# The inverse square roots of the second graph layer's norms: ten VectorE instructions instead of one GpSimd power

## The chip, the cores and the metric

The kernel runs on one core of one Trainium2 chip. TensorE multiplies matrices, VectorE and ScalarE work elementwise, GpSimd does so too and also builds the descriptors of indirect DMAs (gathers and scatters), and SyncE issues plain DMAs and DMA transposes. The engines run side by side, each through its own queue in order, and wait for each other by semaphores. The metric is the device time of one execution in microseconds (us): the median over runs, lower is better.

## The reference, cut to what matters

`x` has 128 graphs of 64 nodes with 128 features. Four layers are added to it in turn, each on a layer norm of `x`:

```python
def _layernorm(x, axis=-1, eps=1e-05):
    m = jnp.mean(x, axis=axis, keepdims=True)
    v = jnp.var(x, axis=axis, keepdims=True)
    return (x - m) / jnp.sqrt(v + eps)

x = x + _L0_gnn_ref(_layernorm(x), adj, ...)   # attention over neighbours
x = x + _L0_ffn_ref(_layernorm(x), ...)        # a shared expert, and the best 2 of 8 experts, weighted
x = x + _L1_gnn_ref(_layernorm(x), adj, ...)   # convolution over neighbours, gated, elu
x = x + _L1_ffn_ref(_layernorm(x), ...)        # the best 2 of 8 experts, unweighted
```

The change is about the last two norms: the factor 1/sqrt(v + eps) of each token, ahead of the second graph layer and ahead of the second expert layer.

## The kernel before, in words

The 8192 tokens are 16 blocks of 512 tokens, a block being four tiles (C = 4) of 128 tokens on the partitions. `X` keeps all of them in SBUF in float32.

The expert layers need all tokens of a group of three to five blocks (GROUPS, line 32) before they can run. The tokens' normalised rows, split into a high and a low half in float16, are scattered by GpSimd to DRAM (`xs`, line 699), sorted by expert; SyncE loads them back transposed (`xs_t`, line 590); TensorE multiplies them with the first weights into `ps_h` (lines 1241 to 1243), ScalarE applies Gelu (`hid`, line 804), TensorE multiplies with the second weights into `ps_y` (line 1281), ScalarE copies it out (`ysb`, line 809), SyncE stores it (`ys`, line 650). From there GpSimd gathers, for each token, its two experts' rows (`gy`, line 714), and VectorE adds them to `X` (combine, line 917, in the first expert layer; lines 1120 and 1122 in the second). One scatter or gather moves 128 tokens for one of the two experts, so a block has eight of each in each expert layer.

The order of all queues comes from one plan of 46 beats (`plan`). A beat has ten slots, up to 16 scatters and gathers, and some units of expert work. A block of kind A (first graph layer and the norm behind it) or C (second graph layer and the norm behind it) starts in a beat and takes four, its four parts. Tables tell in which slot of which part each step stands on each engine: PE_AT, ACT_AT, DVE_AT, POOL_AT, SP_AT (lines 44 to 63). `order` walks the beats and slots and gives each engine its steps in that order. The jobs of GpSimd are spread over the slots of the beat. So an engine in one beat works on up to four blocks.

A block of kind C goes like this. In part 0 VectorE combines (slot 0), takes the statistics of the norm (`stats_b`, slot 1: bn_stats, bn_aggr and the variance plus 1e-5 into `var_b`, line 853). GpSimd raises it to the power -0.5 (`rstd_b`, slot 2, line 689, into `rs_b`) with an array `neg_half` as second operand. VectorE normalises (`norm_b`, slot 4, line 858, into `xn_b`), ScalarE copies the high half (`xhl_b`, line 748), VectorE subtracts for the low half (line 864), SyncE transposes (`tr_b`). In part 1 TensorE has the products with the three graph weights and the adjacency, ScalarE and VectorE the gate and the mix. In part 2 VectorE adds the elu (lines 947 and 950) and takes the statistics of the second norm (`stats_g`, slot 2), GpSimd takes the power (`rstd_g`, slot 3, into `rs_g`), VectorE normalises (`norm_g`, slot 6) into `xn_f`. In part 3 TensorE makes the logits (lines 1192 to 1194), and three beats behind the last block's start the group is routed: `top_two` chooses experts, `ranks` (line 1205) and `give_slots` turn them into row numbers `slot_u` (line 1035), on which the group's scatters wait.

Some waits matter here. GpSimd's queue has the powers between the scatters and gathers, in the order of the plan. A gather waits until VectorE has combined the block two gathers before it (`gy` has two buffers), and the first gather of a group until all its results are stored (`ys_stored`). VectorE's `normalised` waits for the power by the semaphore `rstd`, and all that VectorE has behind it waits too. The small operations of VectorE that depend on each other have a semaphore wait between them each.

## Time and profile before

| | |
|---|---|
| median of 3 runs | 1009.8 us (1009.24 to 1017.43) |
| the profiled execution's own time | 1017.1 us |
| its span in the trace | 1015.2 us |
| mean granted clock of TensorE in it | 0.875 |
| busy: TensorE (PE) | 778.3 us, 77% |
| busy: VectorE (DVE) | 478.8 us, 47% |
| busy: ScalarE (ACT) | 416.6 us, 41% |
| busy: GpSimd (POOL) | 594.2 us, 59% |

In the rows further down, PE is TensorE's products and PEld its weight loads, DVE is VectorE, ACT ScalarE, POOL GpSimd, SP SyncE. A row of a timeline starts with the time from the span's start and the duration in us; "x4" merges four instructions; what stands in brackets is how long the engine idled before it and what ended the idle time ("issue" is nothing that the profile shows). `out<-in` are the program's names, L689 is line 689. A GpSimd DMA row lasts until its descriptors are built, not until the data has landed. Where a window cuts a merged row, the row shows the part inside.

### The profile page before, as it was taken

The page shows a single profiled execution, that of the slowest core. Times are in us where ns is not written, and L with a number is a line of the kernel's source. Part 1 is how long each engine was busy: PE and PEld are TensorE (multiplying, and loading weights), DVE is VectorE, ACT ScalarE, POOL GpSimd, SP SyncE. Part 2 cuts the span into 40 slices and gives each one's busy share as a digit, 9 for nine tenths or more (in the row PEclk, how much of TensorE's full clock was granted, in tenths as well). Part 3 has the DMA queues.
Part 4 walks back from the last instruction along what each step waited for, and adds up shares of the span by engine and source line. Part 5 has one row for each costly group of instructions (what it writes and reads, how often), then busy time and mean ns, then how long its engine had stood idle before and what let it go on. Part 6 is the DMA issues. An engine that isn't in the chain of part 4 may idle for free.

```text
span 1015.2 us, 23019 instructions
## 1 busy us (share of the span) xinstructions
PE 778.3 (77%) x7786; PEld 674.0 (66%) x7786; DVE 478.8 (47%) x1814; ACT 416.6 (41%) x704; POOL 594.2 (59%) x617
## 2 busy tenths in 40 slices
PE   6974777999999999799898798879609978108700
PEld 2342565899999998699888787878609867107700
DVE  3283976574454753656556445656463332201111
ACT  1131533555555555456555445547414633003300
POOL 2000265037550377748761877667778777777775
PEclk9695988999999999899999999879859979658955
DMA  3257256444553243446664366369438688337722
GB/s 90 85 144 211 71 145 140 106 113 117 111 99 60 56 106 103 94 95 116 121 132 92 96 124 117 97 111 208 118 78 172 158 175 158 101 76 155 186 72 72
DMA packets 252032, 118.75 MB, mean 117 GB/s; under 512 B 163173, under 2 KB 241034, under 8 KB 251927
## 3 DMA queue, kind: packets, MB, share of 16 engines
q1 hardware_dynamic: 235542, 83.71, 39.2%
q0 software_dynamic: 16384, 33.59, 12.5%
q8 instruction: 73, 1.20, 0.5%
q14 instruction: 33, 0.26, 0.1%
HBM read 32.30 MB, written 51.38 MB: 82 GB/s over the span
## 4 chain that ended last, share of the span: by engine, by line
POOL 36%; issue 11%; PE 8%; DVE 2%; DMA 2%; ACT 1%; POOLq 0%; SPq 0%; ACTq 0%
POOL gy L714 20%; POOL xs L699 14%; PE ps_y L1281 4%; POOL rs_b L689 1%; POOL rs_g L689 1%; PE ps_h L1241 1%; DMA xs_t<-xs 1%; PE ps_h L1243 1%; PE ps_h L1242 1%; DMA gy<-ys,slot_u 1%; DMA ys<-ysb 0%; PE ps_y L1272 0%; PE ps_s L1205 0%; DMA xs<-xhl,slot_u 0%; DVE X L917 0%
## 5 line engine op out<-in xcount | busy, mean ns | idle before, releaser
L714 POOL DMA_INDIRECT gy<-ys,slot_u x256 | 253.1, 989 | 124.5 <-issue 74.1
L699 POOL DMA_INDIRECT xs<-xhl,slot_u x256 | 257.8, 1007 | 76.4 <-issue 75.3
L804 ACT ACTIVATE hid<-ps_h 128x512 f32<-128x512 f32 x304 | 178.2, 596 | 286.5 <-PE ps_h L1243 212.9
L1281 PE MATMUL ps_y<-w2p,hid 128*128 x1280 | 181.7, 288 | 2.1 <-ACT hid L804 2.1
L1281 PEld LDWEIGHTS ps_y<-w2p,hid 128*128 128x128 f32 x1280 | 161.5, 197 | 10.4 <-issue 2.5
L1241 PE MATMUL ps_h<-xs_t,w1p_h 128*128 128x128 f16 x640 | 120.4, 223 | 21.7 <-ACT hid L804 16.4
L1241 PE MATMUL ps_h<-xs_t,w_h 128*128 128x128 f16 x320 | 66.4, 237 | 89.9 <-DMA xs_t<-xs 87.7
L1242 PE MATMUL ps_h<-xs_t,w1p_h 128*128 128x128 f16 x640 | 120.3, 223 | 0.0
L1243 PE MATMUL ps_h<-xs_t,w1p_l 128*128 128x128 f16 x640 | 120.3, 223 | 0.0
L1281 PE MATMUL ps_y<-w,hid 128*128 x640 | 94.4, 295 | 2.4 <-ACT hid L804 2.4
L1241 PEld LDWEIGHTS ps_h<-xs_t,w_h 128*128 x320 | 33.7, 105 | 92.8 <-issue 91.8
L1281 PEld LDWEIGHTS ps_y<-w,hid 128*128 128x128 f32 x640 | 81.5, 201 | 7.4 <-issue 3.1
L1120 DVE SCALAR_TENSOR_TENSOR X<-X,gy 128x512 f32<-128x512 f32 x16 | 11.1, 691 | 148.2 <-DMA gy<-ys,slot_u 148.2
L1241 PEld LDWEIGHTS ps_h<-xs_t,w1p_h 128*128 x640 | 63.7, 100 | 25.2 <-issue 23.6
L689 POOL TENSOR_TENSOR rs_a<-var_a,neg_half 128x4 f32<-128x4 f32 x16 | 16.3, 1021 | 99.6 <-DVE var_a L853 99.4
L1281 PE MATMUL ps_y<-w2s,hid 128*128 128x128 f32 x512 | 73.6, 289 | 0.0
L858 DVE TENSOR_SCALAR xn_b<-X,mv_b,rs_b 128x127 f32<-128x127 f32 x64 | 19.6, 370 | 112.5 <-POOL rs_b L689 112.5
L689 POOL TENSOR_TENSOR rs_f<-var_f,neg_half 128x4 f32<-128x4 f32 x16 | 16.9, 1056 | 90.8 <-DVE var_f L853 90.6
L1281 PEld LDWEIGHTS ps_y<-w2s,hid 128*128 128x128 f32 x512 | 66.0, 198 | 4.3 <-issue 0.6
L1242 PE MATMUL ps_h<-xs_t,w_h 128*128 128x128 f16 x320 | 66.3, 236 | 0.0
L809 ACT ACTIVATE ysb<-ps_y 128x512 f32<-128x512 f32 x80 | 47.7, 596 | 45.1 <-PE ps_y L1281 41.8
L1243 PE MATMUL ps_h<-xs_t,w_l 128*128 128x128 f16 x320 | 66.1, 236 | 0.0
(221 smaller groups left out, 1638.9 us busy)
## 6 DMA issues: line engine op xcount, KB each, us to landing
ys<-ysb SPq DMA_DIRECT2D x80, 256.0 KB
xs<-adj_b SPq DMA_DIRECT2D x9, 1024.0 KB, 6.0
X<-in_x SPq DMA_DIRECT2D x16, 256.0 KB, 3.3
xs<-xhl,slot_u POOLq DMA_INDIRECT x256, 2.2
gy<-ys,slot_u POOLq DMA_INDIRECT x256
result<-X SPq DMA_DIRECT2D x16, 256.0 KB
adj_a<-in_adj SPq DMA_DIRECT2D x16, 128.0 KB, 2.3
adj_b<-in_adj SPq DMA_DIRECT2D x32, 64.0 KB
```

The lines of the kernel that those rows point to most:

```text
L689: pool.tensor_tensor(ln.rs[:], ln.var[:], neg_half[:, 0:C], ALU.pow).then_inc(ln.rstd, 1)
L699: pool.indirect_dma_start(xs_d[r % XS], bass.IndirectOffsetOnAxis(ap=slot_u[:, r, k, j:j + 1], axis=0), xhl_of(layer, START[layer, g] + j ...
L714: pool.indirect_dma_start(gy[:, n % 2, k, c, :], None, ys_d[layer, GROUP_OF[layer][b]], bass.IndirectOffsetOnAxis(ap=slot_u[:, r, k, c0 + ...
L804: act.activation(hid[b % 4][:], ps_h[b % 3][:], ACT.Gelu, scale=1.0 / WSCALE).then_inc(gelu, 1)
L809: act.activation(ysb[:, f % 3], ps_y[b % 2][:], ACT.Copy).then_inc(y_out, 1)
L858: ins = dve.tensor_scalar(dst[:, c, 0:n], src[:, c, 0:n], ln.mv[:, c, 0:1], ln.rs[:, c:c + 1], ALU.subtract, ALU.mult)
L1120: dve.scalar_tensor_tensor(xb, xb, -1.0, gy[:, n % 2, 0], ALU.add, ALU.add).then_inc(e_add, 1)
L1241: pe.matmul(h[:, t], wh, xs[:, 0, t], start=True, stop=False)
L1242: pe.matmul(h[:, t], wh, xs[:, 1, t], start=False, stop=False)
L1243: ins = pe.matmul(h[:, t], wl, xs[:, 0, t], start=False, stop=True)
L1281: ins = pe.matmul(o, hid[q % 4][:, t], w, start=False, stop=last, skip_group_check=True)
```

## The change

GpSimd's steps `rstd_b` and `rstd_g` go away. VectorE calls a new function `inverse_root` directly behind `stats_b` and behind `stats_g`. It takes the bits of the variance as an integer, halves them, subtracts from the constant 0x5f3759df, and so has a first guess of 1/sqrt; then one step of third order (lines 865 to 873 of the changed kernel) and one of second (lines 875 to 879). These are ten instructions on 128x4 elements, each waiting for the one before it by a semaphore. The norms of kind A keep GpSimd's power.

```diff
 POOL_AT = {
     "A": ({"rstd_a": 0}, {}, {"rstd_f": 5}, {}),
-    "C": ({"rstd_b": 2}, {}, {"rstd_g": 3}, {}),
+    "C": ({}, {}, {}, {}),
 }
...
+        STATS, ROOT = 2 * C + 1, 9
+        root_t = sb("root_t", [P, 2, C])
...
-                if name == "rstd_b":
-                    rstd(b, ln_b)
-                if name == "rstd_g":
-                    rstd(b, ln_g)
...
+            def inverse_root(b, ln):
+
+                def done(i):
+                    dve.wait_ge(ln.roots, ROOT * b + i)
+
+                t, p = root_t[:, 0], root_t[:, 1]
+                dve.wait_ge(ln.stats, STATS * (b + 1))
+                dve.tensor_scalar(t.bitcast(I32), ln.var[:].bitcast(I32), 1, None, ALU.arith_shift_right).then_inc(ln.roots, 1)
+                done(1)
+                dve.tensor_scalar(ln.rs[:].bitcast(I32), t.bitcast(I32), -1.0, MAGIC, ALU.mult, ALU.add).then_inc(ln.roots, 1)
+                done(2)
+                dve.tensor_tensor(t, ln.rs[:], ln.rs[:], ALU.mult).then_inc(ln.roots, 1)
+                done(3)
+                dve.tensor_tensor(t, t, ln.var[:], ALU.mult).then_inc(ln.roots, 1)
+                done(4)
+                dve.tensor_scalar(p, t, 0.375, -1.25, ALU.mult, ALU.add).then_inc(ln.roots, 1)
+                done(5)
+                dve.tensor_tensor(p, p, t, ALU.mult).then_inc(ln.roots, 1)
+                done(6)
+                dve.scalar_tensor_tensor(ln.rs[:], p, 1.875, ln.rs[:], ALU.add, ALU.mult).then_inc(ln.roots, 1)
+                done(7)
+                dve.scalar_tensor_tensor(t, ln.rs[:], -0.5, ln.rs[:], ALU.mult, ALU.mult).then_inc(ln.roots, 1)
+                done(8)
+                dve.tensor_tensor(t, t, ln.var[:], ALU.mult).then_inc(ln.roots, 1)
+                done(9)
+                dve.scalar_tensor_tensor(ln.rs[:], t, 1.5, ln.rs[:], ALU.add, ALU.mult).then_inc(ln.rstd, 1)
...
                     stats(b, X[:, cols_of(b), :], ln_b)
+                    inverse_root(b, ln_b)
...
                     stats(b, X[:, cols_of(b), :], ln_g)
+                    inverse_root(b, ln_g)
```

On GpSimd, in the beats in which blocks 7 to 10 of the second graph layer are gathered, the queue before is this; `gy<-ys_2` is a gather from the third group's results, `xs<-xhl` a scatter:

```order
L689 TENSOR_TENSOR rs_g<-var_g,neg_half 128x4
L714 DMA gy<-ys_2,slot_u 128x128 x15
L689 TENSOR_TENSOR rs_b<-var_b,neg_half 128x4
L714 DMA gy<-ys_2,slot_u 128x128
L689 TENSOR_TENSOR rs_g<-var_g,neg_half 128x4
L714 DMA gy<-ys_2,slot_u 128x128 x3
L699 DMA xs<-xhl,slot_u 6144x256 x8
L714 DMA gy<-ys_2,slot_u 128x128 x4
L689 TENSOR_TENSOR rs_b<-var_b,neg_half 128x4
L714 DMA gy<-ys_2,slot_u 128x128 x4
```

and now, from the same gathers on (line 717 was 714, line 702 was 699):

```order
L717 DMA gy<-ys_2,slot_u 128x128 x24
L702 DMA xs<-xhl,slot_u 6144x256 x8
L717 DMA gy<-ys_2,slot_u 128x128 x8
L702 DMA xs<-xhl,slot_u 6144x256 x8
L717 DMA gy<-ys_2,slot_u 128x128 x8
```

Nothing is left between the DMAs, whose own order is the same.

On VectorE, in block 7's first beat, the queue before has the statistics of the two norms (block 7's first, block 6's second), then the norm:

```order
L853 TENSOR_SCALAR var_b<-mv_b 128x4
L847 BN_STATS st_g<-X 128x6 x4
L849 MEMSET carrier 128x1
L851 BN_AGGR mv_g<-st_g 128x2 x4
L853 TENSOR_SCALAR var_g<-mv_g 128x4
L858 TENSOR_SCALAR xn_b<-X,mv_b,rs_b 128x127 x4
L958 TENSOR_SCALAR lg<-ps_s 128x32
```

and now, from the same variance on (line 852 was 853):

```order
L852 TENSOR_SCALAR var_b<-mv_b 128x4
L861 TENSOR_SCALAR root_t<-var_b 128x4
L863 TENSOR_SCALAR rs_b<-root_t 128x4
L865 TENSOR_TENSOR root_t<-rs_b 128x4
L867 TENSOR_TENSOR root_t<-root_t,var_b 128x4
L869 TENSOR_SCALAR root_t<-root_t 128x4
L871 TENSOR_TENSOR root_t<-root_t 128x4
L873 SCALAR_TENSOR_TENSOR rs_b<-root_t,rs_b 128x4
L875 SCALAR_TENSOR_TENSOR root_t<-rs_b 128x4
L877 TENSOR_TENSOR root_t<-root_t,var_b 128x4
L879 SCALAR_TENSOR_TENSOR rs_b<-root_t,rs_b 128x4
L846 BN_STATS st_g<-X 128x6 x4
```

The same ten stand behind `var_g` too, so that both roots are ahead of the norm of block 7.

## Rows read from the trace of the kernel before

**Rows 1.** Chain that ended last, whole run, shares by line
```profile
by line: POOL gy L714 19.6%; POOL xs L699 14.4%; issue 11.3%; PE ps_y L1281 3.6%; POOL rs_b L689 1.2%; POOL rs_g L689 1.0%; PE ps_h L1241 0.9%; DMA xs_t<-xs 0.8%; PE ps_h L1243 0.7%; PE ps_h L1242 0.7%; DMA gy<-ys,slot_u 0.6%; DMA ys<-ysb 0
```

**Rows 2.** Windows, the powers alone (L689): stretch, length, POOL busy (count), clock, DMA, GB/s
```profile
424.00:549.60 125.60, 9.37 (x9) 0.96 0.60 110
553.30:655.80 102.50, 8.35 (x8) 0.94 0.50 109
665.50:865.30 199.80, 12.48 (x12) 0.85 0.72 148
```

**Rows 3.** Windows: length, busy (count) of PE, PEld, DVE, ACT, POOL; clock, DMA, GB/s
```profile
424.00:549.60 125.60, 118.85 (x1410) 111.94 (x1409) 76.53 (x295) 70.58 (x126) 74.77 (x71) 0.96 0.60 110
549.60:661.80 112.20, 95.16 (x1098) 89.25 (x1097) 54.90 (x217) 54.71 (x98) 81.57 (x80) 0.92 0.50 109
665.50:865.30 199.80, 149.56 (x1706) 138.59 (x1706) 87.61 (x323) 91.35 (x161) 157.26 (x156) 0.85 0.72 148
```

**Rows 4.** Timeline, GpSimd: start, us, instruction, idle before it and releaser
```profile
578.80 0.95 POOL L714 DMA_INDIRECT gy<-ys,slot_u  x1 [0.30 <-issue]
579.77 1.05 POOL L689 TENSOR_TENSOR rs_b<-var_b,neg_half 128x4 f32<-128x4 f32 x1
581.00 1.01 POOL L714 DMA_INDIRECT gy<-ys,slot_u  x1 [0.19 <-issue]
```

**Rows 5.** Timeline, VectorE: two variances, then the norm
```profile
572.15 0.17 DVE L853 TENSOR_SCALAR var_b<-mv_b 128x4 f32<-128x4 f32 x1
573.55 0.17 DVE L853 TENSOR_SCALAR var_g<-mv_g 128x4 f32<-128x4 f32 x1
580.85 1.19 DVE L858 TENSOR_SCALAR xn_b<-X,mv_b,rs_b 128x127 f32<-128x127 f32 x4 [7.13 <-POOL rs_b L689]
```

**Rows 6.** Groups of instructions: busy us, mean ns, idle before by releaser
```profile
L858 DVE TENSOR_SCALAR xn_b<-X,mv_b,rs_b 128x127 f32<-128x127 f32 x64 | 19.6, 370 | 112.5 <-POOL rs_b L689 112.5
```

**Rows 7.** Timeline, ScalarE and TensorE beside the same norm
```profile
582.13 0.63 ACT L748 ACTIVATE xhl_b<-xn_b 128x512 f16<-128x512 f32 x1 [10.18 <-DVE xn_b L858]
583.39 0.28 PE L1241 MATMUL ps_h<-xs_t,w1p_h 128*128 128x128 f16 x1 [6.45 <-ACT hid L804]
```

**Rows 8.** Timeline, VectorE: small instructions that wait for each other
```profile
745.44 0.17 DVE L1024 TENSOR_TENSOR base_f<-end_f,til_f 128x8 f32<-128x8 f32 x1
745.64 0.29 DVE L1026 SCALAR_TENSOR_TENSOR rank_r<-base_f,ps_s 128x128 f32<-128x128 f32 x1
```

**Rows 9.** Timeline: end of the second stretch on GpSimd and VectorE
```profile
645.46 1.05 POOL L689 TENSOR_TENSOR rs_b<-var_b,neg_half 128x4 f32<-128x4 f32 x1
646.54 1.27 DVE L858 TENSOR_SCALAR xn_b<-X,mv_b,rs_b 128x127 f32<-128x127 f32 x4 [8.61 <-POOL rs_b L689]
665.48 0.98 POOL L714 DMA_INDIRECT gy<-ys,slot_u  x1 [9.67 <-DMA ys<-ysb]
```

**Rows 10.** Timeline: VectorE's norm and combine (block 12), gather of block 14
```profile
671.35 1.25 DVE L858 TENSOR_SCALAR xn_b<-X,mv_b,rs_b 128x127 f32<-128x127 f32 x4 [4.39 <-POOL rs_b L689]
683.34 2.31 DVE L917 SCALAR_TENSOR_TENSOR X<-gy,w_r,X 128x128 f32<-128x128 f32 x8
688.62 0.94 POOL L714 DMA_INDIRECT gy<-ys,slot_u  x1 [0.30 <-issue]
```

**Rows 11.** Chain: gather in flight; timeline: the first scatter behind the third stretch
```profile
844.13 3.18 DMA gy<-ys,slot_u
866.10 1.01 POOL L699 DMA_INDIRECT xs<-xhl,slot_u  x1 [0.81 <-DVE slot_u L1035]
```

**Rows 12.** Timeline: GpSimd's DMAs beside two-input instructions of VectorE
```profile
610.57 1.47 POOL L699 DMA_INDIRECT xs<-xhl,slot_u  x1 [0.30 <-issue]
610.49 0.69 DVE L950 SCALAR_TENSOR_TENSOR X<-o_b,X 128x512 f32<-128x512 f32 x1
736.76 0.97 POOL L699 DMA_INDIRECT xs<-xhl,slot_u  x1 [0.30 <-issue]
737.21 0.29 DVE L973 TENSOR_TENSOR work<-work,m_r 128x128 f32<-128x128 f32 x1
```

More of the change, by code:

```diff
@@ L21 @@
 NOT_AGAIN = -1.0e30
+MAGIC = float(0x5f3759df)
 T = 128
@@ L384, in __init__ @@
                 self.var, self.rs = sb(f"var_{n}", [P, C]), sb(f"rs_{n}", [P, C])
-                self.stats, self.rstd, self.xn, self.hi, self.lo = (
-                    sem(f"{s}_{n}") for s in ("stats", "rstd", "xn", "hi", "lo"))
-        STATS = 2 * C + 1
+                self.stats, self.roots, self.rstd, self.xn, self.hi, self.lo = (
+                    sem(f"{s}_{n}") for s in ("stats", "roots", "rstd", "xn", "hi", "lo"))
+        STATS, ROOT = 2 * C + 1, 9
+        root_t = sb("root_t", [P, 2, C])
         ln_a, ln_f, ln_b, ln_g = Norm("a"), Norm("f"), Norm("b"), Norm("g")
```

## The prediction

> **What bounds the kernel now.** I read the chain that ended last first. Over the whole run [rows 1] the two kinds of indirect DMA that GpSimd builds, gathers (L714) and scatters (L699), hold 34% of it, while the two powers to be removed stand in it with 1.2% and 1.0%: 2.2% of 1015.2 us is 22.3 us. That is what leaves if everything else just closes up. It can be less (another wait ends in the same place) or more (a result comes earlier than the slot it now gets in GpSimd's queue), so I cut the span into stretches. Of the 32 removed powers 29 lie in three stretches [rows 2]: nine in the first (424.0 to 549.6 us), eight in the second (553.3 to 655.8), twelve in the third (665.5 to 865.3). The other three stand ahead of the first stretch, where TensorE sets the pace as in it, and I count nothing for them; the tail behind the third stretch has none.
>
> What each stretch is bound by shows in the busy times by stage [rows 3]. In the first, TensorE is busy for 118.85 of 125.6 us, and GpSimd for only 74.8: TensorE's feed-forward work of a group has to end, be stored and only then gathered from. In the second, from the last product of one group to the last of the next (549.6 to 661.8), TensorE is busy for 95.16 of 112.2 us, at a mean granted clock of 0.92, and GpSimd works through from 553.3 to 655.8. In the third GpSimd is busy for 157.3 of 199.8 us, and a DMA of 0.95 us follows each other after a gap of 0.30 [rows 4], one per 1.25 us, so its queue is full. There TensorE has 50 us of idle time. So the first stretch is TensorE's, the third GpSimd's, and the second is shared.
>
> **What is removed, on GpSimd.** A gather starts at 578.80 and takes 0.95 us; without a power the next would start 1.25 us later. With the power of 1.05 us between them it starts at 581.00, 2.20 us later, and takes 1.01 instead of 0.95 us [rows 4]. So one power costs 2.20 - 1.25 + 0.06 = 1.01 us of GpSimd's queue: it lies partly in the gap that two DMAs leave anyway.
>
> **What is removed, as a wait.** The larger effect is where the power stands. The variance of block 7's first norm is there at 572.32 (572.15 + 0.17), its power starts only at 579.77, behind gathers of later blocks, and VectorE's norm starts at 580.85 after idling 7.13 us [rows 4, 5]. Over the run VectorE idles 112.5 us for this result, in 14 waits [rows 6]. What is queued behind it on VectorE (logits, mix, the next combine) waits too, and so does ScalarE, which holds TensorE: at 583.39 a product has waited 6.45 us for ScalarE's activation, which stood behind ScalarE's copy at 582.13, itself 10.18 us late for the norm [rows 7].
>
> **What is added, on VectorE.** Ten dependent instructions on 128x4: three tensor_scalar (two on integer bits), four tensor_tensor, three scalar_tensor_tensor. A small instruction that the next one waits for takes 0.17 us, and the next starts 0.20 us after it (745.44 and 745.64) [rows 8]. So one root is 10 x 0.20 = 2.0 us, and 32 are 64 us on an engine that is busy for 478.8 us. Before shows no root itself, nor a multiply on integer bits. I bound one root from both sides by 1.7 us (ten times the bare 0.17) and 2.9 us (ten times the 0.29 of the 128x128 row behind it), and take 2.0, since the forms are nearest to the 0.17 us row. Latency from variance to norm is then 2.0 us, against 1.05 us plus the queue. In a beat with both norms the first norm gets both roots ahead of it, 4.0 us: the two variances are there at 573.72, so the norm can start at 577.7 instead of 580.85.
>
> **First stretch, -4 us (0 to -9).** GpSimd's nine powers are not on the path: it is busy for 60% of the stretch and waits at the end of it for stored results. TensorE's idle time is 125.6 - 118.85 = 6.75 us, and at a full clock instead of 0.96 it would be some 4.8 us shorter. Some of that idle time is the chain of rows 7; I take 4.
>
> **Second stretch, -13 us (-8 to -17).** GpSimd's part shrinks by 8 x 1.01 = 8.1 us, from 102.5 to 94.4. TensorE has 17.0 us of idle time (112.2 - 95.16), and needs 95.2 us at the clock it had. Its last piece in before starts from a power: at 645.46, then VectorE's norm, the selection of experts, ranks, the last products, and the store, before GpSimd goes on at 665.48 [rows 9]. VectorE had idled 8.61 us for that power; with the root at hand 6 us earlier (8.61 + 1.05 less 4.0 for two roots) the piece is TensorE's alone. Both engines then need about 95 us, and two engines that take turns lose some: 99 instead of 112 us. The floor is GpSimd's 8.1, the top is all 17.
>
> **Third stretch, -12 us (-9 to -12.5).** GpSimd's queue is full: 12 x 1.01 = 12.1 us. TensorE has 50 us to spare. What is late next: GpSimd may not gather block 14 before block 12 is combined. Combine runs from 683.34 to 685.65, the gather starts at 688.62 [rows 10], so 3.0 us are left, and GpSimd comes 2 x 1.01 = 2.0 us sooner there, with VectorE's two roots (4.0 us) in place of a wait of 4.39 us for the power. That just fits. At the end of the stretch GpSimd idles 0.81 us for the slots of the last group. These hang on GpSimd too: the last gather of block 3 is under way from 844.13 for 3.18 us, and only then is SyncE free to load TensorE's last inputs [rows 11]. So both move together.
>
> **What is paid back, +2 us (0 to +5).** One us for places where VectorE had no wait to hide a root in (the last beat of the first stretch, where the norm now follows directly). The other is contention. A scatter that starts at 610.57, while VectorE runs a two-input instruction of 0.69 us since 610.49, takes 1.47 instead of 0.97 us; beside two-input instructions of 0.29 us, as at 737.21, scatters take 0.97 [rows 12]. So the delay is what is left of the VectorE instruction. For instructions of 0.17 us that is under 0.1 us each time a DMA starts beside a root, which is some 1.6 times in 2.0 us, so at most 3 us over the 20 roots of the second and third stretch, and I take 1.
>
> The Trainium skill ("SBUF — State Buffer", Who interferes with whom) says that a VectorE instruction with two SBUF inputs contends with a GpSimd instruction that reads SBUF, and that whichever comes first holds the port for the whole instruction. The trace agrees with the pair at 610 us. By it alone the seven two-input instructions of a root speak against this change; how much they cost is the fourth rival below.
>
> **Sum.** -4 - 13 - 12.1 + 2 = -27.1, so -27 us. The profiled execution took 1017.1 us (span 1015.2 and 1.9 around it), so it would take 990. The median of the runs is 1009.8, with one of three at 1017.43, 0.7% up: the execution with the profile lies at that upper end. The change's part should be the same in both, so I predict 1009.8 - 27 = 983 us.
>
> **Rivals.**
> 1. *Only GpSimd's own time goes.* TensorE's idle times in the first two stretches have other causes, so nothing beyond the powers leaves: 0 + 8.1 + 12.1 - 2 = 18, 992 us. For it: ScalarE also waits for plain products. Against: the 6.45 us wait of rows 7, and the last piece of rows 9. Chance 0.2.
> 2. *More.* TensorE loses nearly all idle time and runs at a higher clock: 9 + 17 + 12 - 2 = 36, 974 us. For it: clock 0.92 in the second stretch. Chance 0.15.
> 3. *A wait on combine takes the place.* With the powers gone, GpSimd runs into blocks that VectorE has not combined, which the 4.0 us of roots per beat push back. At the place of rows 10 a late root would cost 3 us, four such beats 12: 27 - 12 = 15, 995 us. For it: only 3.0 us of slack at block 14. Against: waits of 7.13, 8.61 and 4.39 us that leave VectorE [rows 5, 9, 10], each longer than the 4.0 us of two roots. Chance 0.07.
> 4. *Slower: the roots hold up GpSimd's DMAs.* If each of the seven two-input instructions of a root cost GpSimd the 0.5 us of the pair at 610 us, a root would cost it 3.5 us, and the 20 roots of the second and third stretch 70 us: 983 - 1 + 70 = 1052 us. It decides from 28 / 20 = 1.4 us per root, 0.2 us for each such instruction. Against: the 0.97 us scatters beside the short instructions. Chance 0.04.
>
> Forecast: 0.54, the four rivals 0.46. A change of 1%, 10 us, is about what a measurement here can tell from none. Faster by more than that are the forecast and the first three rivals, 0.96, less 0.03 for their tails, which goes to within 1%; slower is the fourth, 0.04. The range goes from 970 (rival 2, 974, with the top of each stretch, 38.5, and nothing paid back: 971) to 999 (rival 3 with 4 us more paid back; bounds of the root's price included).
>
> **What would show it.** Right: GpSimd's busy time down by 33 us to about 561; VectorE's up by 32 x 10 x 0.17 = 54 to about 533; a root of 2.0 us; no wait for the power before the first norm; the gathers after the second group's store (now 553.3) near 549, those now at 665.5 near 648, those now at 866 near 839; the tail behind unchanged at 149 us. Wrong: if gathers in the third stretch get gaps over 0.3 us, with a combine as releaser (rival 3); if DMAs beside a root take over 1.1 us (rival 4); if the second stretch stays above 103 us (rival 1).

## The result, and the profile after

The changed kernel takes 978.05 us in the median of 4 runs (975.84 to 985.1), the kernel before 1009.52 (1007.94 to 1017.43). The ratio is 0.9685, with a 95% interval of 0.9649 to 0.9721: 3.1% faster, 28 to 35 us. In a second series of the same kernel (below) it was 0.965 (0.9614 to 0.9686).

The page of the changed kernel, part 1 (busy time, share of the span, instructions) and the two groups of GpSimd's DMAs in part 5:

```profile
PE 759.2 (78%) x7786; PEld 661.3 (68%) x7786; DVE 534.7 (55%) x2134; ACT 416.9 (43%) x704; POOL 556.8 (57%) x585
...
L717 POOL DMA_INDIRECT gy<-ys,slot_u x256 | 248.8, 972 | 121.0 <-issue 77.4
...
L702 POOL DMA_INDIRECT xs<-xhl,slot_u x256 | 258.0, 1008 | 79.0 <-issue 75.8
```

GpSimd's busy time fell from 594.2 to 556.8 us and VectorE's rose from 478.8 to 534.7. A gather takes 972 ns in the mean and a scatter 1008, where before it was 989 and 1007: the roots hold up no DMA that one could see here. 61 of the 512 DMAs overlap an instruction of a root in this trace; the 34 gathers among them take 950 ns in the mean, the 27 scatters 972, and the longest takes 1.01 us.

The profiled executions differ by more than the medians, 1015.2 against 973.9 us of span. The part ahead of the second graph layer explains some of it: the last power of the first expert layer's norm starts at 405.7 us before and at 401.5 after, with no change ahead of it, and the first gather that waits for a combine at 444.9 and 440.2. From there to the end it is 570.3 us before and 533.7 after (537.2 in a second profile, below). From there on the stretches can be set against each other. The windows of the changed kernel (length; busy and count of PE, PEld, DVE, ACT, POOL; granted clock, DMA share, GB/s), cut where its own gathers start, answer to [rows 3]:

```profile
440.20:540.80 100.60, 96.72 (x1219) 92.22 (x1217) 81.55 (x352) 64.34 (x115) 57.57 (x57) 1.00 0.61 125
540.80:636.10 95.30, 86.54 (x1061) 81.86 (x1061) 71.43 (x301) 52.69 (x92) 72.69 (x73) 0.98 0.58 127
636.10:825.30 189.20, 146.62 (x1710) 136.07 (x1711) 107.63 (x439) 92.02 (x161) 142.88 (x145) 0.86 0.80 157
```

The windows of [rows 3] begin 21 us earlier; cut at the same gathers as here, the first two stretches before are:

```profile
444.92:553.30 108.38, 101.47 (x1219) 95.54 (x1217) 63.87 (x252) 63.43 (x113) 67.50 (x66) 0.97 0.62 116
553.30:665.48 112.18, 92.70 (x1061) 86.84 (x1061) 57.92 (x227) 53.45 (x94) 81.57 (x81) 0.92 0.49 108
```

In the first stretch TensorE is busy for 96.7 of 100.6 us, at the full granted clock (1.00, that is 2.4 GHz), in the second for 86.5 of 95.3 at 0.98, where it was 101.5 of 108.4 at 0.97 and 92.7 of 112.2 at 0.92. VectorE has gone from 59% busy in the first stretch to 81%. GpSimd at the three starts that end a stretch:

```profile
540.79 0.97 POOL L717 DMA_INDIRECT gy<-ys,slot_u  x1 [26.23 <-DMA ys<-ysb]
...
636.06 0.97 POOL L717 DMA_INDIRECT gy<-ys,slot_u  x1 [0.97 <-issue]
...
825.29 1.01 POOL L702 DMA_INDIRECT xs<-xhl,slot_u  x1 [2.61 <-DVE slot_u L1061]
```

The second of these answers to the last of [rows 9]: where GpSimd idled 9.67 us for the stored results, its queue now reaches them as they arrive. TensorE's last product into `ps_y` of that group ends at 632.33, 3.7 us ahead of the gather, and these 3.7 us are what a gather took from there before too (661.77 to 665.48). The third answers to [rows 11]: the wait for the last group's slots has grown from 0.81 to 2.61 us. VectorE in the beat of block 7, which answers to [rows 5]:

```profile
558.13 0.17 DVE L852 TENSOR_SCALAR var_b<-mv_b 128x4 f32<-128x4 f32 x1
558.33 0.17 DVE L861 TENSOR_SCALAR root_t<-var_b 128x4 int32<-128x4 int32 x1
558.54 0.42 DVE L863 TENSOR_SCALAR rs_b<-root_t 128x4 int32<-128x4 int32 x1
558.99 0.16 DVE L865 TENSOR_TENSOR root_t<-rs_b 128x4 f32<-128x4 f32 x1
...
560.37 0.16 DVE L879 SCALAR_TENSOR_TENSOR rs_b<-root_t,rs_b 128x4 f32<-128x4 f32 x1
560.45 0.86 DVE L846 BATCH_NORM_STATS2 st_g<-X 128x6 f32<-128x128 f32 x4
...
561.77 0.20 DVE L852 TENSOR_SCALAR var_g<-mv_g 128x4 f32<-128x4 f32 x1
...
563.84 0.16 DVE L879 SCALAR_TENSOR_TENSOR rs_g<-root_t,rs_g 128x4 f32<-128x4 f32 x1
563.92 1.12 DVE L884 TENSOR_SCALAR xn_b<-X,mv_b,rs_b 128x127 f32<-128x127 f32 x4
```

The first root runs from 558.33 to 560.53, 2.2 us (its integer multiply took 0.42 us this once; the median is 0.17), the second takes 2.0. Most instructions start 0.20 us apart, as those of [rows 8] did, and over the run the median root takes 2.1 us for the first norm and 2.0 for the second. With both roots done the norm starts at 563.92, without waiting. Of the waits that [rows 6, 7] show, this is left (engine, line, what it waited for; us in total, times, longest), and the wait for slots beside it:

```profile
ACT xhl_b L747 <- DVE xn_b L884: 6.5, 1, 6.5
PE ps_h L1269 <- ACT hid L803: 2.8, 1, 2.8
POOL xs L702 <- DVE slot_u L1061: 2.6, 1, 2.6
```

Before, the three were these, with the wait for the second norm's power beside them:

```profile
ACT xhl_b L748 <- DVE xn_b L858: 41.5, 10, 10.2
PE ps_h L1241 <- ACT hid L804: 18.1, 7, 6.5
POOL xs L699 <- DVE slot_u L1035: 0.8, 1, 0.8
DVE xn_f L858 <- POOL rs_g L689: 8.0, 4, 2.7
```

No wait of VectorE for a root shows in the changed kernel. And the chain that ended last is another one; its shares by line:

```profile
POOL gy L717 11%; PE ps_y L1309 10%; POOL xs L702 7%; PE ps_h L1269 3%; DMA xs_t<-xs 3%; PE ps_h L1271 2%; PE ps_h L1270 2%; PE ps_s L1369 1%; PE ps_y L1300 1%; PE ps_s L1206 1%; PE ps_s L1208 1%; PE ps_s L1207 1%; PE ps_s L1156 1%; DMA xs<-xhl,slot_u 0%; ACT f_b L747 0%
```

Gathers and scatters have 18% of it, where [rows 1] have 34%; the products L1309 alone have 10%. So the chain now runs through TensorE (24% of the span on the page) at least as much as through GpSimd (18%).

### The profile page after: what moved, and what is told of

It reads as the page before. It is cut to its first block, busy times and chain, and to the rows that moved or that the text cites. A ratio compares the mean times of both kernels' runs of the same rounds, so it can differ in the third digit from the quotient of the medians.

```text
span 973.9 us, 23307 instructions
## 1 busy us (share of the span) xinstructions
PE 759.2 (78%) x7786; PEld 661.3 (68%) x7786; DVE 534.7 (55%) x2134; ACT 416.9 (43%) x704; POOL 556.8 (57%) x585
## 4 chain that ended last, share of the span: by engine, by line
PE 24%; POOL 18%; issue 8%; DVE 4%; DMA 3%; ACT 2%; POOLq 0%; ACTq 0%; DVEq 0%; SPq 0%
POOL gy L717 11%; PE ps_y L1309 10%; POOL xs L702 7%; PE ps_h L1269 3%; DMA xs_t<-xs 3%; PE ps_h L1271 2%; PE ps_h L1270 2%; PE ps_s L1369 1%; PE ps_y L1300 1%; PE ps_s L1206 1%; PE ps_s L1208 1%; PE ps_s L1207 1%; PE ps_s L1156 1%; DMA xs<-xhl,slot_u 0%; ACT f_b L747 0%
## 5 line engine op out<-in xcount | busy, mean ns | idle before, releaser
L717 POOL DMA_INDIRECT gy<-ys,slot_u x256 | 248.8, 972 | 121.0 <-issue 77.4
L702 POOL DMA_INDIRECT xs<-xhl,slot_u x256 | 258.0, 1008 | 79.0 <-issue 75.8
L1309 PE MATMUL ps_y<-w2p,hid 128*128 x1280 | 177.3, 283 | 4.3 <-ACT hid L803 4.3
L1309 PEld LDWEIGHTS ps_y<-w2p,hid 128*128 128x128 f32 x1280 | 157.5, 192 | 12.5 <-issue 4.7
L1269 PE MATMUL ps_h<-xs_t,w_h 128*128 128x128 f16 x320 | 65.9, 236 | 84.7 <-DMA xs_t<-xs 81.4
L1269 PE MATMUL ps_h<-xs_t,w1p_h 128*128 128x128 f16 x640 | 116.4, 220 | 9.0 <-DMA xs_t<-xs 5.5
L1270 PE MATMUL ps_h<-xs_t,w1p_h 128*128 128x128 f16 x640 | 116.4, 220 | 0.0
L1271 PE MATMUL ps_h<-xs_t,w1p_l 128*128 128x128 f16 x640 | 116.4, 220 | 0.0
L1309 PE MATMUL ps_y<-w,hid 128*128 x640 | 92.7, 291 | 2.4 <-ACT hid L803 2.4
L1309 PEld LDWEIGHTS ps_y<-w,hid 128*128 128x128 f32 x640 | 79.9, 197 | 7.3 <-issue 3.1
L1309 PE MATMUL ps_y<-w2s,hid 128*128 128x128 f32 x512 | 72.7, 286 | 0.0
L1269 PEld LDWEIGHTS ps_h<-xs_t,w1p_h 128*128 x640 | 62.9, 98 | 10.4 <-issue 9.7
L692 POOL TENSOR_TENSOR rs_f<-var_f,neg_half 128x4 f32<-128x4 f32 x16 | 16.9, 1056 | 90.1 <-DVE var_f L852 89.9
L1309 PEld LDWEIGHTS ps_y<-w2s,hid 128*128 128x128 f32 x512 | 65.3, 196 | 4.3 <-issue 0.6
L1270 PEld LDWEIGHTS ps_h<-xs_t,w1p_h 128*128 x640 | 62.7, 98 | 1.4
```

Source lines behind the costliest of these rows:

```text
L692: pool.tensor_tensor(ln.rs[:], ln.var[:], neg_half[:, 0:C], ALU.pow).then_inc(ln.rstd, 1)
L702: pool.indirect_dma_start(xs_d[r % XS], bass.IndirectOffsetOnAxis(ap=slot_u[:, r, k, j:j + 1], axis=0), xhl_of(layer, START[layer, g] + j ...
L717: pool.indirect_dma_start(gy[:, n % 2, k, c, :], None, ys_d[layer, GROUP_OF[layer][b]], bass.IndirectOffsetOnAxis(ap=slot_u[:, r, k, c0 + ...
L1269: pe.matmul(h[:, t], wh, xs[:, 0, t], start=True, stop=False)
L1270: pe.matmul(h[:, t], wh, xs[:, 1, t], start=False, stop=False)
L1271: ins = pe.matmul(h[:, t], wl, xs[:, 0, t], start=False, stop=True)
```

## The experiments

All times by stretch in this section are differences of starts in a timeline. The first stretch runs from the first gather that waits for a combine (444.92 us before) to the first gather of the third group's results (553.30), the second to the first gather of the fourth group's (665.48), the third to the first scatter of the last group (866.10), the tail to the end. The prediction began its first stretch 21 us earlier. Between the last power of the first expert layer's norm and the start of the first stretch, where three of the removed powers stand, it is 39.2 us before and 38.8 after, so next to nothing moved there.

| kernel | first | second | third | tail | median of runs, us | ratio to before (95%) |
|---|---|---|---|---|---|---|
| before | 108.4 | 112.2 | 200.6 | 149.1 | 1009.5 | |
| before, again | 108.4 | 112.3 | 200.3 | 148.9 | 1013.5 (one) | |
| changed | 100.6 | 95.3 | 189.2 | 148.6 | 978.1 | 0.9685 (0.9649 to 0.9721) |
| changed, again | 102.0 | 95.3 | 191.2 | 148.8 | 976.1 | 0.965 (0.9614 to 0.9686) |
| idle powers | 101.9 | 102.7 | 199.4 | 149.4 | 995.3 | 0.9834 (0.9807 to 0.9861) |
| late token | 102.0 | 106.3 | 191.2 | 148.8 | 986.4 | 0.9742 (0.9715 to 0.9769) |
| first norm only | 103.4 | 104.1 | 196.4 | 148.9 | 990.1 | 0.9782 (0.9733 to 0.983) |
| second norm only | 106.5 | 109.0 | 193.6 | 148.7 | 1000.3 | 0.99 (0.9869 to 0.993) |
| roots twice | 108.2 | 103.4 | 187.4 | 149.7 | 990.3 | 0.9772 (0.9729 to 0.9816) |
| one instruction | 101.8 | 94.7 | 190.5 | 148.0 | 980.1 | 0.9702 (0.9653 to 0.9751) |
| one chain for both | 101.4 | 94.9 | 189.7 | 148.3 | 978.9 | 0.9682 (0.9644 to 0.972) |
| second root later | 104.3 | 94.2 | 192.3 | 149.2 | 980.1 | 0.9684 (0.9646 to 0.9722) |
| all norms | 100.5 | 95.7 | 189.7 | 148.7 | 983.0 | 0.9727 (0.9681 to 0.9774) |

"17 to 19 us above the changed kernel" and the like, further down, are differences of medians, to the changed kernel's 978.1 and to its 976.1. The kernel before was measured in each series too, with medians from 1009.5 to 1011.4. Taken by the ratios instead, the differences come out up to 3.5 us smaller at their lower end (idle powers 15 to 19, late token 6 to 9, roots twice 9 to 12).

**1. The kernel before, again.** No edit.

> The kernel before, unchanged, for a second profile. The profiled execution of before took 1017.1 us, 7 us over the median, and the last power of its first layer stood 4.3 us later than in the changed kernel, though the code up to there is the same. If that is chance from one execution to the next, this one ends near 1009 us and its first gather of the second layer (372.3 in the first profile) comes near 368; the stretches behind it (181 us to the first gather of group 2's results at 553.3, then 112.2, then 200.6, then 149.1) stay within 2 us each. If they differ by more, the gains by stretch read from one pair of profiles are uncertain by as much.

The first gather that waits for a combine started at 441.70 us, 3.2 earlier than in the first profile, and the second layer's first gather at 368.6, where 368 was expected; in all it took 1013.5 us, not the expected 1009. Behind it every stretch came out within 0.3 us of the first. So nearly all that these two executions differ by sits in the first 440 us, and the stretches behind agree to a few tenths in the kernel before. The changed kernel is less regular: its two profiles differ by 1.4 and 2.0 us in the first and the third stretch. A difference by stretch of up to 2 us between single profiles of its variants says nothing.

**2. Idle powers: GpSimd's queue time alone comes back.**

```diff
-    "C": ({}, {}, {}, {}),
+    "C": ({"rstd_b": 2}, {}, {"rstd_g": 3}, {}),
...
+                if name in ("rstd_b", "rstd_g"):
+                    pool.tensor_tensor(unused[:, int(name == "rstd_g"), b], ramp[:, 0:C], neg_half[:, 0:C], ALU.pow)
```

> The changed kernel, with GpSimd's 32 powers back at their old places in its queue, but on constants and waited for by nobody; the norms take VectorE's roots. So GpSimd pays its queue time again, and nothing waits for it. My theory (queue time and lateness each have a part): the second stretch goes back to GpSimd's 102.5 us or a little over, the third gets 12 x 1.01 us back, the first keeps its gain; together +20 us against the changed kernel, 998 us. Rival 'queue time alone': all comes back, 1009. Rival 'lateness alone': 978, no change.

995.3 us, 17 to 19 above the changed kernel. The windows of the second and the third stretch:

```profile
539.05:641.70 102.65, 85.86 (x1061) 81.80 (x1061) 76.62 (x330) 53.07 (x93) 81.40 (x80) 0.95 0.53 117
641.70:841.10 199.40, 145.39 (x1717) 135.35 (x1718) 103.29 (x413) 91.51 (x161) 156.57 (x157) 0.86 0.70 149
```

The second is 102.65 us long, with GpSimd busy for 81.4 of them: it is back at the 102.5 us for which GpSimd worked through before. The third got 8 to 10 us back, close to 12 x 1.01 less the slots that it had waited for. The first kept its gain. The sum was 3 us under the 998 that I expected. "Queue time alone" would have given 1009, "lateness alone" 978; both are out.

**3. Late token: the wait comes back, at nearly no queue time.**

```diff
-    "C": ({}, {}, {}, {}),
+    "C": ({"rstd_b": 2}, {}, {"rstd_g": 3}, {}),
...
+                if name in ("rstd_b", "rstd_g"):
+                    ln, late = (ln_b, late_b) if name == "rstd_b" else (ln_g, late_g)
+                    pool.wait_ge(ln.stats, STATS * (b + 1))
+                    k = int(name == "rstd_g")
+                    pool.memset(token[:, k, b:b + 1], 0.0).then_inc(late, 1)
...
                 if name == "norm_b":
+                    dve.wait_ge(late_b, b + 1)
...
                 if name == "norm_g":
+                    dve.wait_ge(late_g, b + 1)
```

> The changed kernel, with a memset of one column (0.1 us, against 1.05 us for the power) in GpSimd's queue at each old place, and the norm waits for it as well as for VectorE's root. So the queue time is gone, but the norm is as late as GpSimd's queue lets it be. My theory: the first stretch gives back its 8 us, the second 8 of 17, the third little, since GpSimd's queue sets it: +16 us against the changed kernel, 994. Rival 'queue time alone': 978 to 981. Rival 'lateness alone': 1009.

986.4 us, 8 to 10 above the changed kernel, half of what I expected. The starts that end the second and the third stretch, and the waits (us in total, times, longest):

```profile
648.26 0.97 POOL L719 DMA_INDIRECT gy<-ys,slot_u  x1 [12.69 <-DMA ys<-ysb]
...
839.46 1.01 POOL L704 DMA_INDIRECT xs<-xhl,slot_u  x1 [3.96 <-DVE slot_u L1068]
```

```profile
DVE xn_b L891 <- POOL token L734: 35.1, 12, 9.6
ACT xhl_b L754 <- DVE xn_b L891: 23.2, 7, 8.6
```

The second stretch is 106.3 us long and ends with 12.69 us of waiting for TensorE's results: that is the lateness of the norms, and it makes the stretch 11 us longer than in the changed kernel. (This profiled execution took 990.2 us, 4 above the median of its runs.) My miss is the first stretch, which stayed at 102.0. A likely reason is that with the queue 9 us shorter a token comes less late (35.1 us of waits in all, where [rows 6] have 112.5). The two runs together show that there the powers' duration and their place only cost together. The token isn't free of queue time everywhere: it waits for a variance once for 1.49 us in the third stretch, and twice in front of the long wait that ends the first, where it costs nothing.

**4. Roots twice: the VectorE work added by the change, doubled.** A second chain of ten instructions into a tile of its own stands behind each root.

```diff
                     stats(b, X[:, cols_of(b), :], ln_b)
                     inverse_root(b, ln_b)
+                    root_again(b, ln_b)
...
                     stats(b, X[:, cols_of(b), :], ln_g)
                     inverse_root(b, ln_g)
+                    root_again(b, ln_g)
```

> The changed kernel with each root computed twice, the second time into a tile that nobody reads: 320 more small instructions, some 2.0 us more on VectorE per root. It doubles what the change added: VectorE's time and the contention with GpSimd. My theory: VectorE has slack in most beats, and small instructions hardly hold up GpSimd's DMAs: +2 us, at most +5 (978 to 983), and GpSimd's mean DMA stays under 1.03 us. Rival 'the roots are near the edge': with four roots, 8 us, per beat combines get late and GpSimd waits for them: +12 or more, 990 and up. Rival 'contention': the mean DMA of GpSimd rises by 0.1 us, +15 us in the second and third stretch.

990.3 us, 12 to 14 over the changed kernel: my expectation was wrong. The three windows, the wait that grew most, and GpSimd's DMAs (busy us, mean ns, idle before):

```profile
442.50:550.70 108.20, 99.14 (x1219) 92.71 (x1217) 96.30 (x444) 63.66 (x115) 55.33 (x57) 1.00 0.58 116
550.70:654.10 103.40, 88.08 (x1061) 83.48 (x1061) 83.54 (x375) 52.87 (x93) 72.18 (x73) 0.95 0.55 117
654.10:841.50 187.40, 149.40 (x1710) 138.53 (x1711) 129.21 (x564) 91.43 (x161) 142.37 (x145) 0.87 0.77 159
```

```profile
ACT xhl_b L749 <- DVE xn_b L916: 42.7, 10, 11.2
```

```profile
L704 POOL DMA_INDIRECT xs<-xhl,slot_u x256 | 255.0, 996 | 77.9 <-issue 75.8 <-DVE slot_u L1093 1.7 <-DMA ys<-ysb 0.3
L719 POOL DMA_INDIRECT gy<-ys,slot_u x256 | 249.6, 975 | 138.9 <-issue 76.7 <-DMA ys<-ysb 52.5 <-DVE X L975 9.7
```

It is not contention with GpSimd's DMAs: the mean gather takes 975 ns and the mean scatter 996. GpSimd also waits for a combine no more than in the changed kernel (9.7 us, 10.5 there). VectorE is busy for 96.3 of 108.2 us in the first stretch, and ScalarE's copy of the first norm waits 42.7 us instead of 6.5, in front of TensorE's activations. The first two stretches lose 6 to 8 us each, the third none. GpSimd's waits for TensorE's stored results grow from 33.2 to 52.5 us, and the first products' wait for ScalarE's `hid` from 2.8 to 9.9. So a part of the loss goes through VectorE and ScalarE to TensorE; whether by VectorE's time or by the later norms this run doesn't separate.

**5. The changed kernel, again.** No edit.

> The changed kernel, unchanged, beside the variants of this call: 978 us again (975 to 985). By stretch, from the first gather that waits for a combine (440.2) to the first one of group 2's results: 100.6; then 95.3, 189.2, and the tail 148.6, each within 1.5 us; the part ahead of it anything from 437 to 445.

976.1 us. Two waits of GpSimd in the third stretch, one of them new:

```profile
656.19 1.15 POOL L717 DMA_INDIRECT gy<-ys,slot_u  x1 [1.68 <-DVE X L943]
...
825.53 1.01 POOL L702 DMA_INDIRECT xs<-xhl,slot_u  x1 [3.83 <-DVE slot_u L1061]
```

The first is block 14's first gather, the place of [rows 10]: it now waits 1.68 us for block 12's combine (in the first profile 0.44 us, of which 0.30 is the usual gap). The second is the wait for slots, 3.83 us. The third stretch, at 191.2 us, lies outside the 1.5 us that I had given it.

**6. Second root later.** `inverse_root(b, ln_g)` moved from behind `stats_g` to ahead of `norm_g`.

```diff
                     stats(b, X[:, cols_of(b), :], ln_g)
-                    inverse_root(b, ln_g)
                 if name == "norm_g":
+                    inverse_root(b, ln_g)
```

> The changed kernel with the root of the second norm directly ahead of that norm, instead of behind its variance. In a beat with both norms the first norm then has one root ahead of it, not two: it starts 2.0 us earlier, and VectorE's total work is the same. If VectorE's time is what the doubled roots cost (my reading of that run), this changes little: 0 to -2 us against the changed kernel. If it is the lateness of the first norm, it gives 4 us or more back, 974 or less.

980.1 us, ratio 0.9684: 2 us above the changed kernel's first series and 4 above its second, which was measured beside this one. The intervals overlap, so at most it is a little slower. 2 us less of lateness for the first norm brings nothing by now. Since nothing came back, it doesn't show either that VectorE's time is what the doubled roots cost; it speaks only against lateness of the first norm as their whole price.

**7. One chain for both norms.** The variances and roots of both norms lie side by side, and where a beat has both, one chain works on 128x8.

```diff
+        ln_b.var, ln_b.rs, ln_g.var, ln_g.rs = c_var[:, 0], c_rs[:, 0], c_var[:, 1], c_rs[:, 1]
...
-                    inverse_root(b, ln_b)
+                    waiting.append((b, 0))
...
-                    inverse_root(b, ln_g)
+                    waiting.append((b, 1))
                 if name == "norm_b":
+                    inverse_roots()
...
                 if name == "norm_g":
+                    inverse_roots()
```

> The changed kernel with one chain of ten instructions on 128x8 for both norms of a beat, where a beat has both: 20 chains instead of 32, so 120 instructions and about 24 us less on VectorE, and the first norm starts 2.0 us earlier. The doubled roots cost 7.6 us in the first stretch and 8.1 in the second. Going the other way the room is less: in the first stretch TensorE is already busy for 96.7 of 100.6 us, and in the second GpSimd's queue alone takes 94.3 of 95.3. So -2 to -4 us against the changed kernel, 975. Rival 'VectorE's time counts everywhere alike': 12 roots off give 12/32 of the 12 us of the doubled roots, -5 or more.

978.9 us, ratio 0.9682. VectorE's busy time fell to 513.9 us, 21 less, and the total did not fall. The rival, -5 or more, is out. The 2 to 4 us that I expected are within what the series can't tell apart.

**8. First norm only: the second norm's power goes back to GpSimd.**

```diff
-    "C": ({}, {}, {}, {}),
+    "C": ({}, {}, {"rstd_g": 3}, {}),
...
+                if name == "rstd_g":
+                    rstd(b, ln_g)
...
                     stats(b, X[:, cols_of(b), :], ln_g)
-                    inverse_root(b, ln_g)
```

> The changed kernel, with the second norm's power back on GpSimd and its wait back on VectorE: 16 powers are in the queue again. My theory: what VectorE idled for was the first norm's power (112.5 us of waits, against 8.0 for the second), so only queue time comes back, 4 powers in the second stretch and 7 in the third, and VectorE is lighter by 32 us: +9 us, 987. Rival 'each half is worth half': +16, 994.

990.1 us, between the two. The waits for the second norm's power, and the start that ends the second stretch:

```profile
DVE xn_f L886 <- POOL rs_g L692: 25.9, 9, 10.2
```

```profile
644.38 0.99 POOL L717 DMA_INDIRECT gy<-ys,slot_u  x1 [7.16 <-DMA ys<-ysb]
```

The third stretch lost 5 to 7 us, for seven powers. The second lost 8.8 us, more than four powers: VectorE now waits 25.9 us for `rs_g`, where it had waited 8.0 before. In the kernel before, the longer wait for the first norm's power stood in the same queue and covered most of it.

**9. Second norm only: the first norm's power goes back to GpSimd.**

```diff
-    "C": ({}, {}, {}, {}),
+    "C": ({"rstd_b": 2}, {}, {}, {}),
...
+                if name == "rstd_b":
+                    rstd(b, ln_b)
...
                     stats(b, X[:, cols_of(b), :], ln_b)
-                    inverse_root(b, ln_b)
```

> The changed kernel, with the first norm's power back on GpSimd and its wait back on VectorE; the second norm keeps VectorE's root. The late token cost 8 us over 977, queue time for these 16 powers is 4 in the second stretch and 5 in the third, and VectorE is lighter by 32 us. My theory: the parts add up, +8 + 9 = +17 us, 994. Rival 'only queue time': +9, 986. If this and the run with the first norm alone each keep half of the gain, both halves of the change are worth the same, which the waits read from before (112.5 us against 8.0) speak against.

1000.3 us, 22 to 24 above the changed kernel: 6 us more than I expected. Waits (us in total, times, longest):

```profile
DVE xn_b L886 <- POOL rs_b L692: 83.0, 14, 12.6
ACT xhl_b L749 <- DVE xn_b L886: 34.7, 9, 10.3
```

With the first norm's power alone most of the lateness is back (83.0 us of waits), and it costs 4 to 6 us in the first stretch and 14 in the second; the third lost only 2 to 4. So of the gain of about 32 to 34 us the first norm carries some 23 and the second some 13; that is some 3 more than the whole, as one expects if either covers a part of the other's wait; 3 us is also about as much as these differences are uncertain by.

**10. All norms.** `rstd_a` and `rstd_f` off GpSimd too, and `inverse_root` behind `stats_a` and `stats_f`.

```diff
-    "A": ({"rstd_a": 0}, {}, {"rstd_f": 5}, {}),
+    "A": ({}, {}, {}, {}),
...
                     stats(b, X[:, cols_of(b), :], ln_a)
+                    inverse_root(b, ln_a)
...
                     stats(b, X[:, cols_of(b), :], ln_f)
+                    inverse_root(b, ln_f)
```

> The changed kernel with the norms of the first layer on VectorE's root as well, so that GpSimd has no such power left. Ahead of 440 us GpSimd is mostly idle and VectorE waited for these powers only 5.5 and 5.9 us; a root is 2.0 us instead of 1.05, in 16 beats with two of them, and VectorE is busy for 20 of 25 us in parts of this stretch. My theory: queue time there is worth nothing, latency costs: +3 to +10 us against the changed kernel, 983. Rival 'power out of GpSimd's queue is worth 1 us wherever it stands': -20, 957.

983.0 us, ratio 0.9727: at the upper edge of what the changed kernel shows, and no gain, as expected. 32 powers less where GpSimd's queue is not full are worth nothing, once the roots that replace them are paid for; the run doesn't separate the two.

**11. One instruction.** The root is replaced by a straight line in the variance; the inverse square root is left out.

```diff
-                dve.tensor_scalar(t.bitcast(I32), ln.var[:].bitcast(I32), 1, None, ALU.arith_shift_right).then_inc(ln.roots, 1)
...
+                dve.tensor_scalar(ln.rs[:], ln.var[:], -0.25, 1.25, ALU.mult, ALU.add).then_inc(ln.rstd, 1)
```

> The changed kernel with one VectorE instruction in place of the ten: rs = 1.25 - 0.25 var, which leaves the inverse root out and puts a straight line in its place, so the output is another; every later instruction is the same. It takes 1.8 us per root off VectorE, 58 us. This is what the roots cost as they are, the term 'paid back' of the prediction (2 us, 0 to 5). My theory: the second stretch stays at GpSimd's 94.3, the first loses up to 3 of TensorE's idle time, the wait for slots at the end of the third (2.6 to 4.5 us) goes to under 1: -4 to -6 us, 972. Rival 'nothing is paid': 977. Rival 'linear in VectorE's time', from the doubled roots (+13): -12, 965.

980.1 us, ratio 0.9702, the same as the changed kernel within the intervals, and not the 972 that I expected. The starts that end the second and the third stretch:

```profile
633.40 0.98 POOL L717 DMA_INDIRECT gy<-ys,slot_u  x1 [0.30 <-issue]
...
823.86 1.01 POOL L702 DMA_INDIRECT xs<-xhl,slot_u  x1 [4.77 <-DVE slot_u L1042]
```

GpSimd still waits 4.77 us for the slots. As they are, the roots cost nothing that shows (a few us could hide in these intervals), though as much work again costs 12 to 14 us.

## Why the prediction was right

Forecast were 983 us, -27; measured 978, -31.5 (28 to 35), within the range of 970 to 999. The places and the causes were right, and the gain was put 4.5 us too low, in the first two stretches. By its own steps, stretch by stretch in the profiles (which differ by more than the medians, 36.6 and 32.8 us in all from 440 us on):

**GpSimd's queue, right.** One power was taken for 1.01 us. The second stretch shrank to 95.3 us and GpSimd's run of DMAs in it to 94.3 (540.79 to 635.10), where 94.4 was forecast. In the third the run went from 199.8 us to 186.6 (636.06 to 822.68), 13.2 less, where 12.1 was forecast; the wait for slots took 1.8 of it back, and 3.0 and the 1.68 for a combine in the second profile. So -12 came out as -11.4 and -9.4. The idle powers show that it is queue time: they alone cost 17 to 19 us (15 to 19 by the ratios), for 20 powers in the two stretches.

**The first stretch, mis-sized.** -4 was forecast, and it was -7.8 and -6.4, near the end of 0 to -9. TensorE's idle time fell from 6.9 to 3.9 us, and its busy time by 4.8 us at a granted clock of 1.00 instead of 0.97. In the second profile of each kernel the busy time fell by 3.8 us, at 0.98 instead of 0.97. The term of 4 us holds the idle time and nothing of the busy time, though the prediction had the 4.8 us of a full clock on the page. Why the clock came out at 1.00 in one profile and 0.98 in the other isn't shown.

**The second stretch, mis-sized.** -13 was forecast, and it was -16.9 and -17.0 in the two profiles. The step that failed is "two engines that take turns lose some: 99 instead of 112 us". They lose next to nothing: TensorE's results are stored just as GpSimd's queue reaches them, so the stretch is GpSimd's 94.3 us and a gap of 0.97 (95.0 and 0.30 in the second profile, where TensorE's last product ends 4.1 us ahead of the gather instead of 3.7). The forecast had both engines at about 95 us, and the loss that it added for taking turns is what no run shows. The top of the range was the right value.

**What is paid back, not told apart from nothing.** +2 was forecast. The one-instruction kernel says that nothing measurable is paid, and one chain for both norms says so too; neither could tell 2 us from none. That a root takes 2.0 us was right, and that short instructions don't hold up DMAs was right as well: the longest DMA that overlaps a root took 1.01 us. (The pair at 737.21 in [rows 12] has the scatter first, so it isn't a DMA that starts beside such an instruction; those in the last section are.) The tie at block 14 ("that just fits") came out as a tie, with 0.44 and 1.68 us of idle time there. But the reason for the small price, that VectorE has slack, holds only just: as much again costs 12 to 14 us.

**The wait, right in the sum, wrong in the words.** The prediction calls the place of the powers "the larger effect". Its own sum doesn't: it has 20 us for the queue and 9 for the wait (4 in the first stretch, 5 in the second), less 2 paid back. The runs side with the sum. Lateness alone (the late token) costs 8 to 10 us, queue time alone 17 to 19; lateness on top of the idle powers' queue time costs some 14 to 17, the difference between the idle powers and the kernel before. The 112.5 us that VectorE idles for the power are no measure of what the wait costs. Together the two cost 32 to 34, some 5 more than the sum, the first stretch's gain above all, which either alone leaves in place.

The rivals: "only GpSimd's own time goes" (18, 992 us) is out by its own sign, a second stretch above 103 us, and even with norms as late as the token makes them the kernel takes 986. "More" (974, chance 0.15) came nearer than the forecast: it is 4 and 2 us from the two medians, and 983 is 5 and 7 from them. Its cause is there too, for TensorE's idle time in the second stretch fell from 19.5 to 8.8 us and its granted clock rose from 0.92 to 0.98. So its chance looks too low, and that the forecast's own number did well enough rests on the wide range. A wait on combine did not take the place beyond 1.7 us; DMAs were not held up. The busy times came out at 556.8 and 534.7 us, for 561 and 533. The starts forecast near 549, 648 and 839 us came at 540.8, 636.1 and 825.3; 4.7 us of each are what this execution was ahead by at 440 us.

What stays open: why one execution of a kernel needs 3 us more than another ahead of 440 us (3.2 between the two profiles of before, 3.1 between those of the changed kernel), where next to nothing changes; and whether it is VectorE's time or the lateness of its results that the doubled roots cost.

## What to carry to other kernels

A small operation in the queue of the engine that issues the DMAs can cost twice: its own time, if that queue is full, and the time that its result waits behind the DMAs; on an engine with slack ten instructions can be cheaper than one. Price such a move stretch by stretch, since only those where the queue is full (here 20 of 32 operations) pay queue time. And a small wait in the profile behind a large one (8.0 us behind 112.5) says little: take the large one away alone, and the small one grows (25.9).

## What the runs showed of the hardware

A chain of ten instructions on 128x4 takes VectorE 2.0 to 2.1 us, on integer bits about as on floats: shifts and multiplies on integer bits have a median of 0.17 us, float products of two tiles 0.16, and 0.03 to 0.04 us lie between two that depend on each other. A memset of one column on GpSimd between two gathers costs nothing: 0.12 us, in a gap that stays at 0.30 us from one gather to the next.

How long a VectorE instruction with two inputs in SBUF holds up a DMA of GpSimd depends on what is left of it when the DMA starts. Two more pairs from the trace before, beside the one of [rows 12]:

```profile
634.00 1.26 POOL L699 DMA_INDIRECT xs<-xhl,slot_u  x1 [0.30 <-issue]
633.73 0.68 DVE L947 SCALAR_TENSOR_TENSOR X<-f_b,X 128x512 f32<-128x512 f32 x1
...
631.37 1.02 POOL L714 DMA_INDIRECT gy<-ys,slot_u  x1 [0.31 <-issue]
630.88 0.68 DVE L864 TENSOR_TENSOR xhl<-xn_f,xhl 128x512 f16<-128x512 f32 x1
```

With 0.61 us left the DMA took 1.47 us, with 0.41 left 1.26, with 0.19 left 1.02, where one beside nothing takes 0.95 to 0.97. So it is longer by what is left less some 0.12 us, and an instruction of 0.16 us can cost it at most about 0.04 us (an estimate from these pairs), which fits that the roots don't show in the DMAs' times.
